# Another preparation, other engine orders and four more unread products in a two-layer expert kernel

**Profiler page.** The page is one execution under the profiler, slowest core; times in us unless marked ns, Lnnn a source line. Parts: engine busy times, 40 slices in busy tenths (PEclk is TensorE's granted clock), DMA queues, the critical chain, the costliest instruction groups (busy, mean ns, idle before and its releaser), DMA issues.

```text
span 217.6 us, 5254 instructions
## 1 busy us (share of the span) xinstructions
PE 176.3 (81%) x1308; PEld 166.1 (76%) x1308; DVE 130.5 (60%) x638; ACT 95.9 (44%) x312; POOL 113.9 (52%) x172
## 2 busy tenths in 40 slices
PE   7999999999999888887957999701999999997000
PEld 5889899999999778776946889601999999996000
DVE  5533449899989899797635468303344555554154
ACT  2154425485757447564232536204255666544000
POOL 8941203354877986885473522773444555555300
PEclk9999999999999999999695599955799999999955
DMA  4989880599333584745671046530768877216294
GB/s 70 301 248 328 278 186 24 182 282 287 79 90 119 182 205 126 211 87 179 174 212 41 27 146 197 160 97 25 204 188 242 225 218 215 77 40 219 49 379 188
DMA packets 32478, 36.91 MB, mean 170 GB/s; under 512 B 4152, under 2 KB 21392, under 8 KB 32320
## 3 DMA queue, kind: packets, MB, share of 16 engines
q1 hardware_dynamic: 28704, 28.99, 47.2%
q0 software_dynamic: 3264, 7.50, 10.0%
q10 hardware_dynamic: 480, 0.08, 0.2%
HBM read 28.84 MB, written 7.71 MB: 168 GB/s over the span
## 4 chain that ended last, share of the span: by engine, by line
PE 67%; DVE 12%; another core or an unknown queue 9%; issue 4%; DMA 3%; ACT 2%; POOL 1%; ACTq 1%; DVEq 0%; POOLq 0%; SPq 0%
PE bank L1547 15%; PE bank L1532 14%; PE bank L1434 9%; PE bank L1452 8%; PE bank L1333 4%; PE bank L1522 2%; PE bank L1449 2%; PE bank L1319 2%; DMA o_all<-o_rows 2%; PE bank L1465 2%; PE bank L1484 1%; PE bank L1388 1%; DVE y_all L1122 1%; POOL o_rows L606 1%
## 5 line engine op out<-in xcount | busy, mean ns | idle before, releaser
L1227 ACT ACTIVATE hidden<-bank,b_c 128x128 f32<-128x128 f32 x156 | 44.3, 369 | 49.8 <-PE bank L1532 27.1
L1547 PE MATMUL bank<-w_sb,hidden 128*128 x312 | 45.4, 293 | 13.5 <-DVE weighted L973 12.3
L606 POOL DMA_INDIRECT o_rows<-weighted,dest x39 | 37.5, 962 | 30.6 <-DVE weighted L973 25.8
L1547 PEld LDWEIGHTS bank<-w_sb,hidden 128*128 128x128 f32 x312 | 41.2, 206 | 14.8 <-issue 14.7
L1532 PE MATMUL bank<-h_t,win_w 128*128 128x128 f32 x312 | 45.0, 292 | 1.4 <-DVE h_t L951 0.9
L601 POOL DMA_INDIRECT pair_rows<-rows,slot x32 | 31.9, 997 | 21.7 <-DVE slot L904 11.8
L1532 PEld LDWEIGHTS bank<-h_t,win_w 128*128 128x128 f32 x312 | 41.1, 206 | 2.0 <-DVE h_t L951 1.1
L1167 ACT ACTIVATE hidden<-bank,bi_c 128x128 f32<-128x128 f32 x88 | 24.8, 371 | 21.9 <-PE bank L1434 18.4
L970 DVE TENSOR_TENSOR biased<-bank,b_all 128x128 f32<-128x128 f32 x39 | 11.3, 289 | 28.6 <-PE bank L1547 19.1
L1434 PE MATMUL bank<-x_t,win_w 128*128 (+1 forms) x176 | 25.8, 299 | 0.5 <-issue 0.5
L1452 PE MATMUL bank<-wo_sb,hidden 128*128 x176 | 24.9, 288 | 0.0
(11 more groups left out here) (239 smaller groups left out, 245.5 us busy)
## 6 DMA issues: line engine op xcount, KB each, us to landing
win_w<-in_L_cond_exp_w_dram SPq DMA_DIRECT2D x39, 256.0 KB
win_w<-in_L_cond_Wi_dram SPq DMA_DIRECT2D x22, 256.0 KB
pairs<-pair_rows SPq DMA_DIRECT2D x39, 65.0 KB
wo_sb<-in_L_cond_Wo_dram SPq DMA_DIRECT2D x8, 256.0 KB, 5.9
w_sb<-in_L_cond_exp_w_dram SPq DMA_DIRECT2D x8, 256.0 KB
o_all<-o_rows SPq DMA_DIRECT2D x4, 512.0 KB, 5.4
y_rows<-y SPq DMA_DIRECT2D x11, 128.0 KB
o_all<-in_x_dram SPq DMA_DIRECT2D x4, 256.0 KB, 5.3
```

Of the source, the lines that this page charges most:

```text
L606: pool.indirect_dma_start(o_rows, bass.IndirectOffsetOnAxis(dest[:, w:w + 1], 0), weighted[:, w % OUTS, :], None).then_inc(o_stored[w % OU ...
L1227: A.activation(hidden[:, w % 3, ft * P:(ft + 1) * P], bank[w % 2][:, ft * P:(ft + 1) * P], ACT.Relu, bias=b1_flat[:, bass.ds(bias, FT)][:, ...
L1547: last = mm(bank[3 + w % 2][:, 0:D], hidden[:, w % 3, ft * P:(ft + 1) * P], w2_sb[:, bass.ds(expert, FF)][:, ft * D:(ft + 1) * D], start=( ...
```

**Starting point.**

| | before |
|---|---|
| time, median of 3 (lowest to highest) | 217.78 us (216.32 to 219.26) |
| profiled execution, its time / its span | 219.39 us / 217.6 us |
| TensorE matmul busy | 176.3 us (81%), 1308 instructions |
| VectorE / ScalarE / GpSimd busy | 130.5 / 95.9 / 113.9 us |
| chain that ended last: TensorE / VectorE / unknown queue | 67% / 12% / 9% |
| first `up` on TensorE begins at | 19.71 us |
| last matmul ends, about | 198 us |

**Reference program.**

```python
# layer 0: each sample has one expert (of 8), given
h = gelu(einsum('bsh,bhi->bsi', x, Wi[e]) + bi[e])        # 128 -> 512
r = einsum('bsi,bih->bsh', h, Wo[e]) + bo[e] + x          # 512 -> 128
x = layernorm(r) * gamma[e] + beta[e]
# layer 1: norms over features and over time, a scale and a shift per subject (a small MLP)
h = (x - mu) * rsqrt(var + 1e-5) * ln_g + ln_b
h = (h - h.mean(1)) * rsqrt(h.var(1) + 1e-8) * softplus(ga) + be   # ga, be from the subject
gates, idx = top_k(softmax(h @ router_w), 2)                       # per token, 2 of 8 experts
y = sum over the 2: gate * (relu(h @ exp_w1[i] + exp_b1[i]) @ exp_w2[i] + exp_b2[i])
return x + y
```

**Change tried.** x comes in two halves of the steps, each by two transfers, so that a partition holds every second step of a sample and not a half of its steps; places and the permutation follow. gamma and beta are no longer taken for the first four windows by products with a one-hot row: the whole tables are loaded to all partitions from the sync queue behind the fourth window's weights, and the products, the copies and their buffers go. Two more of Wo's parts are loaded ahead of the words that name the experts. The bias products stand before the last eight sorting products; VectorE reads the words into registers between the sorting copies. TensorE runs eleven unread products in place of seven. The orders of all engines are written anew; the diff shows the first part and GpSimd's last scatters, not the rest.

```diff
-        perm = perm2[:, 0:NS]
+        perm = perm2[:].rearrange("p (n h) -> p h n", h=2)[:, 0, :]
...
-            for i in range(4):
-                sp.dma_start(x_s[:, i * 4:(i + 1) * 4, :],
-                             x.rearrange("n (h t) d -> (n h) t d", h=2)[:, i * 4:(i + 1) * 4, :]).then_inc(x_landed[i], 16)
+            x_steps = x.rearrange("n (t h) d -> n h t d", h=2)
+            for i in range(2):
+                for h in range(2):
+                    sp.dma_start(x_s[h::2, i * 8:(i + 1) * 8, :], x_steps[:, h, i * 8:(i + 1) * 8, :]).then_inc(x_landed[i], 16)
...
-            for e in range(3):
+            for e in range(5):
                 load_wo(e)
             sp.wait_ge(s["words_ready"], 1)
             experts = {}
...
 
             for w in range(8):
                 load_in_first(w)
-                if w in (1, 2):
-                    for e in range(2 * w + 1, 3 * w + 2):
+                if w == 1:
+                    for e in range(5, E):
                         load_wo(e)
-                if w == 6:
-                    sp.wait_ge(s["filler_ready"], 1)
-                    sp.dma_start(pair_rows.rearrange("(e r) c -> r e c", e=E)[0:P], filler[:]).then_inc(s["filled"], 16)
+                if w == 3:
+                    sp.dma_start(gamma_all[:], gamma.rearrange("e d -> (e d)").partition_broadcast(P)).then_inc(s["gains"], 16)
+                    sp.dma_start(beta_all[:], beta.rearrange("e d -> (e d)").partition_broadcast(P)).then_inc(s["betas"], 16)
+
+            def store_filler():
...
-            for i, src in enumerate((gamma, beta)):
-                pool.dma_start(gain_r[:, i, :], src).then_inc(s["gain_rows"], 16)
...
-            pool.wait_ge(s["wo"], 16 * E)
-            for dst, src in ((gamma_all[:], gamma), (beta_all[:], beta)):
-                pool.dma_start(dst, src.rearrange("e d -> (e d)").partition_broadcast(P)).then_inc(s["gains"], 16)
...
-            for w in range(1, 4):
-                store_out(w)
-            scatter(4, 0, 3)
-            store_out(4)
-            store_out(5)
-            scatter(4, 3, 4)
-            for w in range(6, 34):
+            store_out(1)
+            store_out(2)
+            scatter(4, 0, 1)
+            store_out(3)
+            scatter(4, 1, 4)
+            for w in range(4, 33):
...
-            V.tensor_tensor(place_of[:], place_part[:].unsqueeze(2).to_broadcast([E, NS, 2]),
-                            of_expert[:].unsqueeze(2).to_broadcast([E, NS, 2]), ALU.mult).then_inc(s["place_ready"], 1)
+            V.scalar_tensor_tensor(place_of[:], place_part[:].unsqueeze(2).to_broadcast([E, NS, 2]), 2.0,
+                                   of_expert[:].unsqueeze(2).to_broadcast([E, NS, 2]), ALU.mult, ALU.mult).then_inc(s["place_ready"], 1)
...
+            experts, starts = {}, {}
+            dve.wait_ge(s["words_ready"], 1)
+            load_expert(dve, experts, 0)
+            load_expert(dve, experts, 8)
             sort_x(0, 0, 4)
+            load_expert(dve, experts, 16)
+            load_start(dve, starts, 0)
+            dve.wait_ge(s["bias_mm"], 1)
+            own.mark(V.tensor_copy(bo_c[:], bank[5][:, FT * NWP:(FT + 1) * NWP]))
+            V.tensor_copy(bi_c[:], bank[5][:, 0:FT * NWP].rearrange("p (a n) -> p a n", a=FT)).then_inc(s["small_out"], 1)
             dve.wait_ge(s["style_mm"], 4)
             dve.wait_ge(s["style_bias"], 16)
             V.tensor_tensor(sty[:], bank[7][0:NU, 4 * NU:4 * NU + 2 * D], sb2[:], ALU.add).then_inc(s["style_out"], 1)
-            sort_x(1, 4, 4)
-            V.tensor_copy(upto[:], upto_mask[:])
-            sort_x(3, 12, 2)
-            dve.wait_ge(s["bias_mm"], 1)
-            own.mark(V.tensor_copy(bo_c[:], bank[5][:, FT * NWP:(FT + 1) * NWP]))
-            V.tensor_copy(bi_c[:], bank[5][:, 0:FT * NWP].rearrange("p (a n) -> p a n", a=FT)).then_inc(s["small_out"], 1)
-            own.join()
...
+            sort_x(2, 8, 4)
+            load_start(dve, starts, 1)
+            sort_x(3, 12, 2)
+            sort_x(4, 14, 2)
+            load_start(dve, starts, 2)
...
-                if w < 4:
-                    return (gamma_first[:, w, :], bank[2 + w // 2 * 3][:, (2 * (w % 2) + 1) * D:(2 * (w % 2) + 2) * D])[i]
                 return (gamma_all, beta_all)[i][:, bass.ds(expert_at(dve, experts, w, D), D)]
 
-            def keep_gamma(p):
-                dve.wait_ge(s["gains_mm"], p + 1)
-                V.tensor_copy(gamma_first[:, 2 * p:2 * p + 2, :],
-                              bank[2 + 3 * p][:].rearrange("p (h i d) -> p h i d", h=2, i=2)[:, :, 0, :]).then_inc(s["gamma_kept"], 1)
-
             def shift(p):
-                if p < 2:
-                    dve.wait_ge(s["gamma_kept"], p + 1)
-                elif p == 2:
-                    dve.wait_ge(s["gains"], 2 * 16)
+                if p == 0:
...
-            load_expert(dve, experts, 0)
-            add_out_bias(0, 6)
+            add_out_bias(0, 3)
+            film_tables()
+            add_out_bias(3, 14)
             late_constants()
-            load_start(dve, starts, 0)
-            load_start(dve, starts, 1)
-            add_out_bias(6, 11)
-            load_expert(dve, experts, 8)
-            add_out_bias(11, 15)
-            load_start(dve, starts, 2)
-            load_expert(dve, experts, 16)
-            keep_gamma(0)
+            add_out_bias(14, 15)
             moments1(0)
+            add_out_bias(15, 17)
             shift(0)
-            add_out_bias(15, 16)
-            film_tables()
-            add_out_bias(16, 17)
+            add_out_bias(17, 19)
+            moments1(1)
+            shift(1)
             apply1(0)
-            add_out_bias(17, 18)
-            moments1(1)
+            add_out_bias(19, 20)
+            apply1(1)
...
+            act.wait_ge(s["xt_mm"], 2)
+            A.copy(x_t[:, 0:N].rearrange("p (n j h) -> p j n h", h=2, j=S // 2)[:, 4:8], sorted_part(1, 4)).then_inc(s["xt_act"], 1)
...
-                if t % 4 == 0:
-                    pe.wait_ge(x_landed[t // 4], 16)
-                product = mm(sorted_part(i, n)[:, t - first].rearrange("p h n -> p (h n)"), x_s[:, t, :], perm2[:],
+                if t % 8 == 0:
+                    pe.wait_ge(x_landed[t // 8], 2 * 16)
+                product = mm(sorted_part(i, n)[:, t - first].rearrange("p n h -> p (n h)"), x_s[:, t, :], perm2[:],
...
-            idle_products(2)
+            idle_products(3)
             pe.wait_ge(s["emb_landed"], 16)
             T.transpose(bank[6][0:SE, 0:NU], emb[:], ident[0:NU, 0:NU]).then_inc(s["emb_mm"], 1)
             pe.wait_ge(s["dve_const"], 2)
...
             pe.wait_ge(s["groups_ready"], 1)
             mm(bank[4][0:E, 0:4], tri[0:E, 0:E], each_of[:], start=True, stop=False)
             mm(bank[4][0:E, 2:4], ones[0:E, 0:E], each_of[:, 0:2], start=False, stop=True).then_inc(s["groups_mm"], 1)
-            idle_products(1)
+            idle_products(2)
             pe.wait_ge(s["layer0_landed"], 16)
             pe.wait_ge(s["emb_out"], 1)
             style(0, hw1[:], emb_t[:], SH)
-            idle_products(1)
+            idle_products(2)
             pe.wait_ge(s["place_ready"], 1)
             mm(bank[4][:, 16:17], place_of[:].rearrange("e n h -> e (n h)"), ones[0:E, 0:1],
                start=True, stop=True).then_inc(s["place_mm"], 1)
+            idle_products(1)
             pe.wait_ge(s["layer1_landed"], 2 * 16)
             style(1, hw2[:], hyp_t[:], SH)
-            idle_products(1)
             pe.wait_ge(s["perm_ready"], 1)
             sort_x(0)
-            sort_x(1)
             pe.wait_ge(s["windows_ready"], 1)
             mm(bank[4][0:1, 24:27], iota_part[0:E, 0:1], win_sum[:, 0:3], start=True, stop=True)
             mm(bank[4][0:1, 27:30], rest_base[:], win_sum[:, 3:6], start=True, stop=True).then_inc(s["words_mm"], 1)
-            sort_x(2)
-            sort_x(3)
+            for t in range(1, 6):
+                sort_x(t)
             pe.wait_ge(s["layer2_landed"], 2 * 16)
             style(2, sw1[:], hyp2_t[:], SH2)
-            sort_x(4)
-            sort_x(5)
+            sort_x(6)
+            sort_x(7)
             pe.wait_ge(s["style_out"], 3)
             pe.wait_ge(s["style_end_landed"], 16)
             mm(bank[7][0:NU, 4 * NU:4 * NU + 2 * D], sty_t[:], sw2[:], start=True, stop=True).then_inc(s["style_mm"], 1)
-            for t in range(6, S // 2):
-                sort_x(t)
             pe.wait_ge(s["biases"], 2 * 16)
             for ft in range(FT):
                 mm(bank[5][:, ft * NWP:(ft + 1) * NWP], bi_r[:, ft * P:(ft + 1) * P], win_hot[:], start=True, stop=True)
             mm(bank[5][:, FT * NWP:(FT + 1) * NWP], bo_r[:], win_hot[:], start=True, stop=True).then_inc(s["bias_mm"], 1)
-
-            def first_gains(p):
-                if p == 0:
-                    pe.wait_ge(s["gain_rows"], 2 * 16)
-                else:
-                    pe.wait_ge(s["small_out"], 1)
-                for h in range(2):
-                    w = 2 * p + h
```

(183 more changed lines are left out.)

82 lines of the change are left out of this document (36 added, 46 removed).

**Effect.** Faster: a run takes 1.9% less time than it did.

The changed kernel takes 213.73 us (median of 10 runs, 212.08 to 216.57) against 218.2 us before (10 runs, 215.26 to 219.37). The ratio is 0.9812, with a 95% interval of 0.976 to 0.9865, so about 4.1 us came off. Of the 8.2 us between them about half is the change.

The account below looks back on a forecast made before the run. The prediction took TensorE to bound the first 60 us. Its terms, 4 + 2 + 1 - 1 + 1.5, gave about 7.5 us off and 210.3 us, 8 times in 10 between 204 and 216 us.

Parts of the forecast that it names:

- a gain of over 2%: Whole kernel: the changed kernel faster than the one before by over 2%, chance 0.72.
- TensorE bounds the first 60 us: Start of the kernel: TensorE is the limit for 60 us, as the trace shows almost no idle time on it.
- The early pace: TensorE's start: without thin gain products the higher clock comes near 20 to 23 us, not about 32 us, giving about 4 us.
- The gain products, 3 us: TensorE's start: taking out the gain products saves 2.07 us at low pace and about 1 us for the second call.
- The unread products, 1 us: TensorE: four more cost up to 2 us at low pace, half falling into waits for VectorE; 1 us in the sum.
- The scatters' order, 1.5 us: End of the routing: only one store among the last block's scatters, worth 1 to 2 us, 1.5 us in the sum.
- From 36 us on VectorE is nearly as full, so not all of the lead survives: From 36 us: VectorE is busy 21.83 of 24 us, so part of the lead is lost, though its gamma copies go.

**Why the prediction came near, and which steps of it failed.**

The prediction was 210.3 us, a gain of about 7.5 us, in a range of 204 to 216 us. The median is 213.73 us and lies in that range, with a gain of 4.1 us by the ratio (0.9812, 0.976 to 0.9865); a gain of over 2%, the case it held likeliest, is neither met nor ruled out. The sum behind it was for the most part made of the wrong terms, and that the time came out in the range is in good part luck.

**The main cause is the preparation, and in it the time at which VectorE is free for the first statistics.** The changed preparation with the kernel before's orders from the first window on took 211.88 us (ratio to before 0.9731, 0.9657 to 0.9805), the whole gain. In the traced executions the statistics of the first pair of windows begin at 32.31 us before and at 24.73 us after the change. Two things have to be done by then: TensorE's second `down` product, which ended at 32.27 us before, and VectorE's own earlier work, which ended at 30.68 us; after the change they ended at 24.69 and 23.23 us. With TensorE alone brought forward, by three more unread products, that `down` ended 5.4 us earlier, yet the statistics began only at 31.50 us, with VectorE waiting for no one, and the time was 218.63 us. With VectorE's six register loads also moved ahead of the residual's bias sums, at the same pace of TensorE, the statistics began at 26.57 us and the time was 213.2 us, 5.4 us less. The loads moved alone took the kernel before to 211.41 us (0.9726, 0.9672 to 0.9781), in an execution in which TensorE's pace rose early too. The prediction gave the register loads no term at all, though the idle time around the bias sums (0.77, 2.34, 0.17 and 0.99 us) stood in the trace.

**"TensorE bounds the first 60 us" was wrong.** It was read from a TensorE that is never idle there. In the trace before it did come last at the first statistics, but only 1.6 us behind VectorE. In the kernel before with three more unread products TensorE was 5.4 us ahead at the second window's end, the statistics came 0.81 us earlier, TensorE stood 2.79 us waiting for VectorE at 39.2 us, and the time was no better: 218.63 us, ratio 1.0052 (1.0007 to 1.0098). Much of what looked like a full TensorE was filling the time that VectorE took.

**The early pace was forecast as worth 4 us, brought about by the thin gain products going.** It did come early, at about 12.5 us and not at 20 to 23 us, but not for that reason, and by itself it was worth nothing. The pace rose at about 16 us in the kernel before with only VectorE's loads moved, which still had the gain products and had TensorE's program of before unchanged; and the kernel before with three more unread products had it at 18.7 us and gained nothing. On the start the Trainium skill, in "TensorE: Matmul & The Clock Gate", Part 1, says that it varies from run to run where the higher clock begins, since the monitor's window does not start with the kernel. The traces agree: with the same TensorE rows up to 12.89 us, the twenty sorting matmuls there took 4.64 us in the kernel before and 4.00 us in the one with the loads moved, and the pace rose at about 32 and 16 us. The page gives half a microsecond either way for that spread; here it is some 16 us, and the measurement decides.

**The gain products, 3 us, were TensorE's time and not the path's.** The kernel before with the loads alone moved still has them, at 211.41 us; no run takes them out alone.

**The unread products, 1 us, came near in size.** Four were priced and three were added; by the forecast's own row, 1.65 us for three, four would be 2.2 us and not 2 us. Three fewer in the changed kernel bring the first `up` 1.18 us forward, without a time that can be told from the changed kernel's. Three more in the kernel before cost 0.5% of 217.57 us, 1.1 us, with the pace risen early as well, so the two are not parted there. They are not what brings the pace forward in the changed kernel: with eight in place of eleven the bias products at 12.80 us took 1.07 us, the high pace, and the time was 212.86 us.

**The scatters' order, 1.5 us, gave nothing that shows.** The last scatter begins 12.3 us earlier than before, but the store behind the wait that follows only 8.3 us earlier, as eight stores in place of five come after it. The changed preparation with the old orders, where the last scatter again stands behind two stores, kept the whole gain.

**"From 36 us on VectorE is nearly as full, so not all of the lead survives" named the right engine.** It was used as a discount on TensorE's lead; VectorE's own start was the term.

**Open.** In the traced kernel before TensorE came last at the first statistics, so by that trace early loads alone should give nothing at its late pace; no run has that pair, and as only one execution of each kernel was traced, it is not known how often the pace is late. In the changed kernel the register loads late (212.23 us), or the loads and the bias products late (211.1 us), cost nothing. The traces show why in part: put back there, the loads leave VectorE idle for 2.4 us in place of 4.3 to 4.5 us, its bias sums begin at 19.4 to 19.7 us in place of 22.2 to 22.5 us, and the first statistics still begin by 26.12 us. What each other part of the change adds to that lead (the cheaper copies of x, the gamma copies that went, the early pace, the place of the loads behind other sums) was not parted. The changed kernel is also not faster than the one with the loads alone moved (213.73 against 211.41 us). The five kernels with the new orders have times that lie up to 8.2 us apart, 210.52 to 218.67 us in the widest, where the kernel before with loads early stays within 210.45 to 211.93 us; each trace is of an execution near the lower end of its kernel's times, so they can't show why.

**What to carry to other kernels.**

An engine that is never idle is not thereby the limit: give it a lead and see whether it is kept or spent waiting. Where two engines reach the same point within 2 us of each other, as here at the first statistics, bringing one of them forward shows little; bring both. Before pricing products, look at the idle time that the profile puts down to nothing ("issue") on the engine that the others wait for: six register loads there cost 5.4 us of the kernel's time, and they left fewer gaps where VectorE had work queued or waited anyway. Products that only keep TensorE busy have to be tried against the same kernel without them.

**What the runs showed of the hardware that was not expected.**

The granted clock in the records does not show the first low stretch. In the windows view of the kernel before, 28 to 32 us has 1.00 in that column, although the eight matmuls of a `down` took 1.91 us at 28.37 us and 1.06 us at 33.23 us, the lower and the higher of TensorE's two levels (1.2 and 2.4 GHz):

```profile
28.00:32.00 4.00, 4.00 (x20) 4.00 (x21) 1.53 (x6) 0.68 (x3) 0.00 (x0) 1.00 0.91 207
```

```profile
28.37 1.91 PE L1452 MATMUL bank<-wo_sb,hidden 128*128 x8
...
33.23 1.06 PE L1452 MATMUL bank<-wo_sb,hidden 128*128 x8
```

One register load from on-chip memory took 0.30 to 0.31 us on VectorE's queue in most places, 0.56 to 0.57 us for the queue's first one, and in the kernel before 1.08 and 0.58 us for the two that followed the short dependent operations of the late constants. The Trainium skill, in "DMA: Bandwidth & Descriptors", under latency and other measured facts, has a floor of about 600 ns for a `tensor_load`; the rows here go below it, 0.298 us, and the measurement decides. What made the two long ones long was not tried.
